# Audio tower: half of the expert-weight splitting moved to the tokenizer, VectorE's short chains braided

## The diff under test

Half of the expert weights (the 32 chunks of experts 0 to 3) is no longer split in attention. In each of the eight tokenizer steps e, four chunks go through four staging buffers: three lie in memory that attention uses later (two in os_, one in setup_part), the fourth is wraw. Behind each half step's silu ScalarE rounds two chunks, behind each copy of the output VectorE splits two, and behind each store SyncE waits for the two splits and loads the same two buffers for e + 1. The first four loads stand in the preparation, behind the copies of the masks. In attention only the steps d = 0 and d = 1 of each sequence still round and split a chunk, instead of all four; the piece of the last step that stood behind the loop is gone.

Three pairs of VectorE chains are written as one, so that instructions of both stand between two drains: maxima's rows with the places (d = 3), the normalising of the output with the statistics of the first layer norm (d = 1), and the choice of experts with the gates (d = 2).

```diff
+        stage_rows = (os_[:, 0:NG, :].rearrange("p g n -> p (g n)"), os_[:, :, :].rearrange("p g n -> p (g n)")[:, 2 * D:4 * D],
+                      setup_part[:, 3 * BS * 2 - 2 * D:3 * BS * 2])
+        stage = [t[:, 0:2 * D].rearrange("p (w d) -> p w d", w=2) for t in stage_rows] + [wraw[:, :, :]]
+        EARLY = E
+        def stage_part(sp, e, j):
+            sp.dma_start(stage[j][:, 0, :], w1_rows[bass.ds(e, 1), :, j * D:(j + 1) * D]
+                         .rearrange("o p f -> (o p) f")).then_inc(stage_loaded[j], 16)
+            sp.dma_start(stage[j][:, 1, :], w2_rows[bass.ds(NG * e + j, 1), :, :]
+                         .rearrange("o p f -> (o p) f")).then_inc(stage_loaded[j], 16)
...
                 for m in (*unit.values(), *mask["q"], *mask["k"]):
                     sp.dma_start(m[LOW:128, :, :], m[0:LOW, :, :]).then_inc(masks_copied, 16)
+                for j in range(NG):
+                    stage_part(sp, 0, j)
...
+                def store_and_stage(e):
+                    for u in range(2):
+                        tokens(e, (u,))
+                        for j in (2 * u, 2 * u + 1):
+                            sp.wait_ge(stage_low, 4 * e + j + 1)
+                            stage_part(sp, e + 1, j)
...
+                def round_stage(e, j):
+                    act.wait_ge(stage_loaded[j], 32 * e + 32)
+                    act.copy(w_part(e, j, 0), stage[j]).then_inc(stage_high, 1)
...
+                silu = tok["main_scalar"](act)
+                def tokens(e, first=False, only=(0, 1)):
+                    for u in only:
+                        silu(e, first, (u,))
+                        for j in (2 * u, 2 * u + 1):
+                            round_stage(e, j)
...
-                        if not (last and d == 3):
-                            round_w(b, d)
+                        if d < 2:
+                            round_w(b, hb, u, d)
...
-                round_w(LAST, NG - 1)
...
+                def split_stage(e, j):
+                    dve.wait_ge(stage_high, 4 * e + j + 1)
+                    dve.tensor_tensor(w_part(e, j, 1), stage[j], w_part(e, j, 0), ALU.subtract
+                                      ).then_inc(stage_low, 1)
...
+                def place_and_rows_of_max(m, b, u, first):
+                    dve.drain()
+                    dve.wait_ge(max_ps, m)
+                    m4 = mx[:, :, :].rearrange("p t (r a) -> p t r a", a=2)
+                    dve.tensor_scalar(max_cells[:, :, :, :, 0].bitcast(F32R), m4, -1.0, None, ALU.mult)
+                    for k in range(2):
+                        dve.tensor_tensor(hot[:, k, :, :], hot[:, k, :, :], rank[:, :, :], ALU.mult)
+                    dve.drain()
+                    dve.scalar_tensor_tensor(out=max_cells[:, :, :, :, 1].bitcast(F32R), in0=m4, scalar=-1.0,
+                                             in1=max_cells[:, :, :, :, 0], op0=ALU.mult,
+                                             op1=ALU.subtract).then_inc(max_rows, 1)
+                    for k in range(2):
+                        dve.tensor_reduce(slotf[:, :, k:k + 1], hot[:, k, :, :], AX.X, ALU.add)
+                    dve.drain()
+                    if not first:
+                        dve.wait_ge(scattered, 64 * b)
+                    dve.tensor_copy(slot[:, :, :], slotf[:, :, :]).then_inc(slots_ready[u], 1)
+                def norm_o_and_ln1_stats(b):
+                    dve.wait_ge(turn_o_ps, 2 * b + 1)
+                    o = ps[0:TT, BM, :].rearrange("p (h c) -> p h c", c=32)
+                    dve.reciprocal(rden[:, 0, :], o[:, :, DK])
+                    dve.wait_ge(ln_loaded, 16 * b + 64)
+                    for t in range(2):
+                        dve.bn_stats(st6[:, 0, t, :], h_ln[:, t, :])
+                    dve.drain()
+                    dve.tensor_tensor(on[:, 0, :].rearrange("p (h c) -> p h c", c=DK), o[:, :, 0:DK],
+                                      rden[:, 0, :].unsqueeze(2).broadcast_to([TT, H, DK]),
+                                      ALU.mult).then_inc(o_normed, 1)
+                    for t in range(2):
+                        dve.bn_aggr(mv[:, 0, t, :], st6[:, 0, t, :])
+                    dve.drain()
+                    dve.tensor_scalar(less_mean[:, 0, :], mv[:, 0, :, 0], -1.0, None, ALU.mult)
+                    dve.tensor_scalar(var_e[:, 0, :], mv[:, 0, :, 1], EPS, None, ALU.add).then_inc(ln1_var, 1)
+                def choose_and_gates(b, u):
+                    for t in range(2):
+                        dve.max_index(topi[:, t, :], top[:, t, :], lg[:, t, :])
+                    dve.wait_ge(lg_exp, b + 1)
+                    dve.tensor_reduce(small[:, 0, :], ex[:, :, :], AX.X, ALU.add)
+                    dve.drain()
+                    dve.tensor_copy(topf[:, :, :], topi[:, :, 0:2])
+                    dve.reciprocal(small[:, 1, :], small[:, 0, :])
+                    dve.drain()
+                    for k in range(2):
+                        dve.tensor_tensor(hot[:, k, :, :], iota_e[:, :, :].broadcast_to([TT, 2, E]),
+                                          topf[:, :, k:k + 1].broadcast_to([TT, 2, E]), ALU.is_equal)
+                    dve.tensor_tensor(ex[:, :, :], ex[:, :, :],
+                                      small[:, 1, :].unsqueeze(2).broadcast_to([TT, 2, E]), ALU.mult)
+                    dve.tensor_copy(pay[u][:, :, D + E], token[:, :])
+                    dve.drain()
+                    dve.tensor_tensor(hotb[:, :, :], hot[:, 0, :, :], hot[:, 1, :, :], ALU.add).then_inc(hot_ready, 1)
+                    dve.tensor_scalar(token[:, :], token[:, :], float(S), None, ALU.add)
+                    dve.drain()
+                    dve.tensor_tensor(pay[u][:, :, D:D + E], ex[:, :, :], hotb[:, :, :], ALU.mult)
...
                         for j in (2 * u, 2 * u + 1):
+                            split_stage(e, j)
...
-                        if more:
+                        if more and not (d == 3 and back2):
                             rows_of_max(n + 2)
...
-                        if d == 1 and back1:
+                        if d == 1 and back1 and not last:
+                            norm_o_and_ln1_stats(b - 1)
+                        elif d == 1 and back1:
                             norm_o(b - 1, 0)
-                        if d == 1 and not last:
+                        elif d == 1:
                             ln1_stats(b + 2)
                         if d == 2 and back2:
-                            choose(b - 2)
-                            gates(b - 2, u)
-                        if d == 3 and back2:
-                            place(b - 2, u, before == 2)
-                        if not (last and d == 3):
-                            split_w(b, d)
+                            choose_and_gates(b - 2, u)
+                        if d == 3 and back2 and more:
+                            place_and_rows_of_max(n + 2, b - 2, u, before == 2)
+                        elif d == 3 and back2:
+                            place(b - 2, u)
+                        if d < 2:
+                            split_w(b, hb, u, d)
...
-                split_w(LAST, NG - 1)
```

More of the change, by code:

```diff
@@ L242, in main_sync, with tokens @@
     def main_sync(sp):
-        def tokens(e):
-            for u in range(2):
+        def tokens(e, only=(0, 1)):
+            for u in only:
                 sp.wait_ge(h_ready, 2 * e + u + 1)
@@ L263, in main_vector @@
     def main_vector(dve):
-        def tokens(e, first=False):
-            for u in range(2):
+        def tokens(e, first=False, only=(0, 1)):
+            for u in only:
                 dve.wait_ge(h_ps, 2 * e + u + 1)
@@ L439, in attention @@
         w_loaded, w_high, w_low = sem("w_loaded"), sem("w_high"), sem("w_low")
+        stage_rows = (os_[:, 0:NG, :].rearrange("p g n -> p (g n)"), os_[:, :, :].rearrange("p g n -> p (g n)")[:, 2 * D:4 * D],
+                      setup_part[:, 3 * BS * 2 - 2 * D:3 * BS * 2])
+        stage = [t[:, 0:2 * D].rearrange("p (w d) -> p w d", w=2) for t in stage_rows] + [wraw[:, :, :]]
+        stage_loaded = [sem(f"stage_loaded{j}") for j in range(NG)]
+        stage_high, stage_low = sem("stage_high"), sem("stage_low")
+        EARLY = E
         w1_rows = w1.rearrange("e (c p) f -> (e c) p f", p=128)
@@ L607, in residual, with load_part, batch @@
                     load_res(sp, b)
[L609 to L613, removed]
+                def load_part(b, hb, odd, d):
+                    if isinstance(b, int) and b == 0 and d == 0:
+                        sp.wait_ge(stage_low, NG * EARLY)
+                    else:
+                        sp.wait_ge(w_low, 2 * b + d)
+                    at, col = EARLY + hb, 2 * odd + d
+                    sp.dma_start(wraw[:, 0, :], w1_rows[bass.ds(at, 1), :, col * D:(col + 1) * D]
                                  .rearrange("o p f -> (o p) f")).then_inc(w_loaded, 16)
```

(83 more changed lines are left out.)

## The computation

```python
h = tok(x, W_h, b_h, W_o, b_o, W_r, b_r)        # 16 x 250 x 256, silu MLP on patches plus a linear residual
h = h + attn(layernorm(h), W_dq, W_uq, W_dkv, W_uk, W_uv, W_o)   # 16 heads of 16, causal softmax
z = layernorm(h)
probs = softmax(z @ router_w + router_b)
topv, topi = top_k(probs, 2)
gates = sum(one_hot(topi, 8) * topv[..., None], axis=-2)
for e in range(8):
    out = out + gates[..., e:e+1] * (gelu(z @ w1[e] + b1[e]) @ w2[e] + b2[e])
return h + out
```

## Baseline

| what | us |
|---|---|
| median of 3 runs | 1018.81 |
| lowest and highest | 1017.4, 1021.61 |
| the profiled execution's own time | 1016.59 |
| its span | 1014.7 |
| TensorE busy | 929.0 (92%) |
| VectorE busy | 653.0 (64%) |
| ScalarE busy | 530.0 (52%) |

### Its profile

How to read it: one execution, slowest core, us unless ns; L and a number is a source line. 1 busy time by engine, 2 the same in 40 slices (tenths; PEclk the granted TensorE clock), 3 DMA queues, 4 the chain that set the end, 5 groups by cost and what they waited for, 6 DMA issues and landing times. The chain is left out here.

```text
span 1014.7 us, 28191 instructions
## 1 busy us (share of the span) xinstructions
PE 929.0 (92%) x9079; PEld 776.3 (77%) x9080; DVE 653.0 (64%) x1810; ACT 530.0 (52%) x1058; POOL 242.9 (24%) x291
## 2 busy tenths in 40 slices
PE   2999799999998999999998779999999999999996
PEld 2787567777776777777776678889899899889875
DVE  4222677888888888888886545555555555555543
ACT  1232578888787878788876404233233333323331
POOL 4000000022222211122222331233223223224322
PEclk9899799999999999999997879999999999999999
DMA  4122111232223222322232242223223323322310
GB/s 89 54 66 74 32 53 52 74 86 79 90 85 94 82 75 70 92 81 79 82 90 75 73 130 74 48 39 58 47 43 59 48 43 58 49 43 46 45 28 2
DMA packets 70189, 65.56 MB, mean 65 GB/s; under 512 B 19772, under 2 KB 63734, under 8 KB 70006
## 3 DMA queue, kind: packets, MB, share of 16 engines
q1 hardware_dynamic: 51286, 47.30, 17.0%
q0 software_dynamic: 18272, 16.98, 9.7%
q10 hardware_dynamic: 576, 0.56, 0.2%
HBM read 37.87 MB, written 27.73 MB: 65 GB/s over the span
## 5 line engine op out<-in xcount | busy, mean ns | idle before, releaser
L1575 ACT ACTIVATE hg<-ps,b1s 128x256 f32<-128x256 f32 (+1 forms) x312 | 115.5, 452 | 261.6 <-PE ps L1734 261.6
L1734 PE MATMUL ps<-xs,ws 128*128 128x256 bf16 (+1 forms) x1872 | 199.4, 263 | 2.6 <-issue 1.9
L1734 PEld LDWEIGHTS ps<-xs,ws 128*128 x1872 | 171.5, 98 | 26.4 <-issue 4.7
L1749 PE MATMUL ps<-ws,hs 128*128 x1680 | 189.7, 273 | 0.0
L1749 PEld LDWEIGHTS ps<-ws,hs 128*128 128x128 bf16 x1680 | 163.8, 98 | 19.3 <-issue 0.3
L821 POOL TENSOR_TENSOR rstd<-var_e,minus_half 125x2 f32<-125x2 f32 x33 | 25.6, 776 | 439.9 <-DVE var_e L931 439.8
L1691 POOL DMA_INDIRECT out<-yt,target x70 | 113.9, 1628 | 48.1 <-issue 48.1
L671 ACT ACTIVATE p<-ps 125x752 f32<-125x752 f32 x128 | 102.1, 797 | 19.3 <-PE ps L1220 17.8
L1625 DVE CAST hs<-hg 128x1024 bf16<-128x1024 f32 (+1 forms) x78 | 49.9, 640 | 83.4 <-ACT hg L1575 83.1
L687 ACT ACTIVATE qs<-ps 2x500 fp32r<-2x500 f32 x128 | 74.0, 578 | 31.9 <-PE ps L1252 30.1
L1627 DVE TENSOR_TENSOR hs<-hg,hs 128x1024 bf16<-128x1024 f32 (+1 forms) x78 | 87.1, 1116 | 2.7
(11 more groups left out here) (220 smaller groups left out, 1582.7 us busy)
## 6 DMA issues: line engine op xcount, KB each, us to landing
wraw<-in_L_ffn_w SPq DMA_DIRECT2D x128, 128.0 KB
tile_in<-rows SPq DMA_DIRECT2D x31, 272.0 KB, 3.1
h_ln<-acc SPq DMA_DIRECT2D x17, 250.0 KB
acc<-ws SPq DMA_DIRECT2D x16, 250.0 KB
h_new<-acc SPq DMA_DIRECT2D x16, 250.0 KB
out<-h_new SPq DMA_DIRECT2D x16, 250.0 KB
out<-yt,target POOLq DMA_INDIRECT x70, 4.1
tile_in<-rows SPq DMA_DIRECT2D x8, 136.0 KB, 2.1
```

The lines of the kernel that those rows point to most:

```text
L1575: ins = act.activation(hg[u][:, j, 0:n * 128], hidden(j)[:, 0:n * 128], ACT.Gelu, bias=b1s[:, bass.ds(e, 1), j])
L1734: mm = pe.matmul(hidden(j)[:, 0:m * 128], w, xs[u][:, c, xp, 0:m * 128], start=n == 0, stop=n == 3 * DC - 1)
L1749: mm = pe.matmul(ps[:, BY + u, t * D:(t + 1) * D], hs[u][:, j, hp, t * 128:(t + 1) * 128], w, start=j == 0 and hp == 0 and wp == 0, stop=j ...
```

## Measured

The kernel now needs 4.5% more time.

The changed kernel took 1064.62 us (median of 4 runs, 1063.18 to 1065.38) against 1018.11 us: a ratio of 1.0449, 95% interval 1.0426 to 1.0472. It is slower by 46 us; 1009 us had been forecast.

What follows compares the result with a forecast made beforehand. In attention TensorE's waits for VectorE's maxima were the time to gain, then TensorE's own work binds; the tokenizer's added work fits in idle time. 1018.8 - 11 (attention) - 1 (tail) + 2 (first loads, change to attention) = 1009 us, range 1000 to 1017.

Steps and rivals of the forecast that it cites:

- the weights' work fits into the tokenizer's idle time: Tokenizer: 32 added roundings (19.5 us) and 32 subtractions (22.2 us) fit in idle time; ScalarE busy 16.8, VectorE 15.0 of 60 us.
- 2 us for the first loads and the change to attention: Start of the kernel and passage from tokenizer to attention: 2 us added to the forecast time.
- the strongest way: Tokenizer: loads issued behind splits land late, hold ScalarE before silu; 1.5 us in 16 half steps, TensorE loses 24 us, about 1033 us.
- all ways to a slower time together: Whole kernel: chance 0.09 of slower, beside 0.73 of faster by over 0.5% and 0.18 of within 0.5%.
- DMA's share of 0.25: Tokenizer before the change: DMA's share, cited with the engines' busy times for the added work fitting in idle time.
- attention gains 0.8 us in each of 14 sequences, 11 us: Attention: VectorE gets about 1.9 us back a sequence; 0.8 us shortens the time, 11 us over about 14 full sequences.
- TensorE's waits for the maxima: Attention, d = 2 and d = 3: weight loads wait 0.40 and 0.84 us; at most these 1.24 us can be gained.
- the loads of attention cost nothing: Attention: the forecast sum has no term for the weight loads there, only a gain of 11 us.
- The tail: End of attention, after the full sequences: loses one rounding and one subtraction, a gain of up to 1 us.

## Afterwards

### Why the prediction was wrong

**The main cause.** Weights that landed late stood in the program of ScalarE ahead of work that TensorE needed. In attention, SyncE issued the second chunk of weights of each sequence behind the reload of the residual: behind its wait and behind its 250 KB. In ten of 14 sequences ScalarE could round the chunk only 6.1 to 7.1 us after the second of its two loads was issued; it stood still in front of the rounding for 22.8 us in all, and with it the exponentials, the splits and the maxima. With nothing but these two transfers exchanged the kernel took 1030.96 us instead of 1064.62: 33.7 of the 46 us. In the tokenizer, a buffer's next chunk was issued only behind the split that freed it (which ended at 66.49 us in one half step of the trace), and ScalarE asked for it behind its very next silu (at 66.72 us); between 40 and 115 us ScalarE waited 39.5 us for such chunks, and TensorE's output matmuls and their weight loads sat idle for 20.7 us until the silu behind them was done, where the kernel before had 0.9 us. With the rounding put half a step later as well the kernel took 1015.26 us, another 15.7 us less.

**Step by step.**

- That the weights' work fits into the tokenizer's idle time: right for the work, wrong for the stage. With all 32 roundings and 32 subtractions kept and the loads of 28 of the 32 chunks left out, the output matmuls took 68.7 us against 68.1 before. With all the loads they took 83.2. The sum had 2 us for the first loads and the change to attention, and nothing for the other loads. The first loads cost 2.7 us: their eight issues hold SyncE from 24.6 to 28.5 us, and the tokenizer's first matmul starts at 29.1 us instead of 26.4. The change to attention cost 0.1 us, and the late landings, which had no term, 15.1 us.
- That slower would come by loads that land late and hold ScalarE in front of the next silu: this was named as the strongest way, at 24 us, and it happened at 15 us; all ways to a slower time together got a chance of 0.09, since DMA's share of 0.25 was read as room. The share says how much more could be moved, not when a transfer lands: a half step lasts 4.1 us (VectorE's copies start at 33.91 and 38.02 us in the kernel before), and from the end of a split over SyncE's issues to the next rounding from the same buffer it took 5.6 us (66.49 to 72.08 us).
- That attention gains 0.8 us in each of 14 sequences, 11 us: the sign of the mechanism was right and the size was not. With the two transfers exchanged, attention was 6.0 us shorter than before (406.8 against 412.8), 0.4 us in each sequence. TensorE's waits for the maxima did fall by about what was counted, from 6.9 to 3.2 us in some four sequences, but less than half of that came back as time; where the rest went is not shown. The braided chains alone gave 1018.39 us against 1017.73, no gain; whether they help once VectorE has less to do was not tried.
- That the loads of attention cost nothing (the sum has no term for them): this step failed, and it decided the outcome, with 30.2 us more between the first and the last residual addition. The forecast weighed the work of TensorE, VectorE and ScalarE and not SyncE's order of issues. In the kernel before, two of a sequence's four chunks were loaded ahead of the residual; in the changed one only the first of its two.
- The tail and the experts' stage: unchanged from the last residual addition on, 436.8 us against 436.9. Up to 1 us had been expected from the rounding and the subtraction that went from the last step. They stood ahead of that last addition, and a gain there is not shown: the last two residual additions are 12.6 us apart before, 11.7 us in the changed kernel and 12.7 us in each run with the two transfers exchanged.

**What carried the small wait so far.** Sequences in which ScalarE waited 2.0 to 2.9 us took 31.4 to 33.3 us (30.2 us in the last of them), those with a wait of 0.2 to 0.9 us mostly 28.7 to 29.2 us; with the two transfers exchanged a sequence took about 28.1 us. In one of the long sequences TensorE waited 2.61 us for the maxima, and the granted clock was 0.50, the lower of its two levels, in the stretch behind it. In the whole changed kernel TensorE was busy for 945.5 us at a mean granted clock of 0.954, with the two transfers exchanged for 933.9 us at 0.962, with as many matmuls. So some 12 of the 33.7 us are, by this reading, matmuls at the lower clock, and the rest is waiting.

The Trainium skill says in "DMA: Bandwidth & Descriptors", section "Queues, rings and completion order", that SyncE has one ring on each DMA engine and that a DMA engine consumes descriptors in the order of the ring. The traces fit that: with the 250 KB ahead of them on the queue the weights were rounded 4.4 to 7.1 us after their second issue, each time after a wait; with the weights issued first, 4.9 us after it in twelve of 14 sequences, without a wait.

**What stays open.** How the late landing in attention divides between the residual's wait and its bytes was not tried apart. In one long sequence the weights were issued 0.9 us later behind the subtraction than with the transfers exchanged: some 0.35 us are the residual's wait, 0.54 us its own issue. ScalarE waited there for 2.1 us, so the late issue alone does not account for it; that the bytes make the rest is argued from the order on the queue. The order alone does not fix the landing either: in four of the 14 sequences the weights, issued in the same order, could be rounded 4.4 to 5.0 us after the second issue and not 6.1 to 7.1. In the 2 us that begin some 0.5 us after the first weight issue DMA was busy for a share of 0.60 in one of the four (289 to 291 us), and of 0.27 in the long sequence (350 to 352 us); why is not known.

### What to carry to other kernels

Before moving work into an engine's idle time, follow its data: when is the buffer free, which waits and transfers stand ahead of the load on its queue, and when does the engine, in its own program order, ask for it; then compare that time with the length of a step, not with the share of DMA that is free. Where a load arrives late, first exchange it with a transfer that is wanted later, or ask for the data half a step later; here two such moves, with no work taken away, gave back 49 us. A braid that saves drains can bring a wait forward, so look at which semaphore its first instruction needs.

### What the runs showed of the hardware

A transfer of 128 KB landed a median 3.2 to 4.1 us after its issue in the changed kernel, by the profile's rows of DMA issues for three destinations. Two such transfers issued about 0.5 and 1.1 us behind one of 250 KB, with indirect scatters running beside them, had both landed 6.1 to 7.1 us after the second issue in ten sequences and 4.4 to 5.0 us in four. DMA was busy for 0.65 of the time at 208 GB/s in the stretch from 352 to 356 us. In the next 4 us TensorE was busy for 1.67 us, and the granted clock was 0.50 in the 4 us after that and 0.66 in the following ones, while the mean over attention was 0.98 with the two transfers exchanged: one wait was paid for twice, by the wait itself and by the slower matmuls behind it.
